# Two float32 units, a second layer five steps behind, and paired weight splits in a recurrent and expert kernel

### Which function is being tuned?

```python
def step(h_prev, xw_t):
    h_next = jnp.tanh(xw_t + h_prev @ Wh)      # x_t @ Wx + b comes in as xw_t
    return (h_next, h_next)
...
x = x + L0(x, cond)          # recurrent layer one, h0 = cond
x = x + L1(x, cond)          # recurrent layer two, h0 = cond
...
for e in range(E):           # E = 4, D = 128, H = 512
    h = gelu(x @ ew1[e] + eb1[e])
    y = h @ ew2[e] + eb2[e]
    out = out + w_be[:, e][:, None, None] * mask[e][None, :, None] * y
shared = gelu(x @ sw1 + sb1) @ sw2 + sb2
x = x + out + shared
...
x = x + ((x * ys[:, None, :]) @ weight) * d[:, None, :]
```

### What does the change do?

The second recurrent layer follows the first by five steps, and everything placed relative to it moves one step forward. The first two units, shared expert steps 0 to 3 and expert 0 steps 0 to 7, use the plain float32 weights, x2T and hidden blocks in one plain matmul in place of the three of fp32r, and their hidden blocks are not split. The weight splits stand at steps 13, 15, ... 31, the two of an expert two steps apart, in the order shared, 3, 1, 0, 2.

```diff
@@ -14,7 +14,7 @@
 SHARED = E
 
 
-LAG = 6
+LAG = 5
 STEPS = T + LAG
 G = 4
 FILL0 = LAG + 5
@@ -43,13 +43,16 @@
 WEIGHT_ORDER = [SHARED, 0, 3, 1, 2]
 
 X_CHUNKS = [(0, 1, 0, None), (1, 2, 1, 1), (2, 4, 2, 3), (4, 8, 0, 5)]
-SPLIT_STEP = {SHARED: (7, 10), 0: (13, 16), 3: (19, 21), 1: (25, 28), 2: (31, 34)}
+SPLIT_ORDER = [SHARED, 3, 1, 0, 2]
+SPLIT_STEP = {SHARED: (13, 15), 3: (17, 19), 1: (21, 23), 0: (25, 27), 2: (29, 31)}
 
 
 WARM_START, WARM_WAIT = 7, 2
 WARM_STEP = [2] * 2 + [1] * 14
 SMALL_END = FILL0 + 2 * AHEAD + 1
 PSUM_FROM = 15
+PLAIN_UNITS = 2
+PLAIN = PLAIN_UNITS * NB
 
 
 NEWTON = 3
@@ -175,7 +178,7 @@
 
         early_units = [u for u in routed_units if end_step(u) < GATE_END]
         late_units = [u for u in routed_units if end_step(u) >= GATE_END]
-        weight_rank = {e: i for i, e in enumerate(WEIGHT_ORDER)}
+        weight_rank = {e: i for i, e in enumerate(SPLIT_ORDER)}
 
         def gelu_out(k, n):
             return hid[:, k % HB, 0:n] if k < PSUM_FROM else hid_ps[k % HPS][:, 0:n]
@@ -311,7 +314,10 @@
                 e, j, _, n = block(k)
                 act.wait_ge(hid_mm, k + 1)
                 if HB <= k < PSUM_FROM:
-                    act.wait_ge(hid_ready, k - HB + 1)
+                    if k - HB < PLAIN:
+                        act.wait_ge(down_done, k - HB + 1)
+                    else:
+                        act.wait_ge(hid_ready, k - HB - PLAIN + 1)
                 nc.scalar.activation(gelu_out(k, n), hid_ps[k % HPS][:, 0:n], ACT.Gelu_apprx_tanh,
                                      bias=bias_col[:, e * NB + j:e * NB + j + 1]).then_inc(hid_act, 1)
                 if k >= PSUM_FROM:
@@ -446,12 +452,14 @@
 
             def hidden_split(k):
                 n = block(k)[3]
+                if k < PLAIN:
+                    return
                 dve.wait_ge(hid_act, k + 1)
                 if k >= HB:
                     dve.wait_ge(down_done, k - HB + 1)
                 if k < PSUM_FROM:
                     nc.vector.tensor_copy(hid_hi[:, k % HB, 0:n], gelu_out(k, n)).then_inc(hid_top, 1)
-                    dve.wait_ge(hid_top, k + 1)
+                    dve.wait_ge(hid_top, k - PLAIN + 1)
                 else:
                     dve.wait_ge(hid_top_act, k - PSUM_FROM + 1)
                 nc.vector.tensor_tensor(hid_lo[:, k % HB, 0:n], gelu_out(k, n),
@@ -578,7 +586,7 @@
                     gate_inputs()
                 if s == 15:
                     mod_out()
-                for e in WEIGHT_ORDER:
+                for e in SPLIT_ORDER:
                     if SPLIT_STEP[e][0] == s:
                         split_up(e)
                     if SPLIT_STEP[e][1] == s:
@@ -672,15 +680,23 @@
             def up(k):
                 e, j, c0, n = block(k)
                 if k % NB == 0:
-                    pe.wait_ge(up_ready, weight_rank[e] + 1)
-                    pe.wait_ge(x2_ready, (UNITS[k // NB][2] + G - 1) // G)
+                    quads = (UNITS[k // NB][2] + G - 1) // G
+                    if k < PLAIN:
+                        pe.wait_ge(up_in[e], 16)
+                        pe.wait_ge(x2_sum, quads)
+                    else:
+                        pe.wait_ge(up_ready, weight_rank[e] + 1)
+                        pe.wait_ge(x2_ready, quads)
                 if k >= HPS:
                     if k - HPS < PSUM_FROM:
                         pe.wait_ge(hid_act, k - HPS + 1)
                     else:
-                        pe.wait_ge(hid_ready, k - HPS + 1)
+                        pe.wait_ge(hid_ready, k - HPS - PLAIN + 1)
                 w = slice(j * P, (j + 1) * P)
                 o = hid_ps[k % HPS][:, 0:n]
+                if k < PLAIN:
+                    nc.tensor.matmul(o, up_raw[:, e, w], x2T[:, c0:c0 + n], start=True, stop=True).then_inc(hid_mm, 1)
+                    return
                 nc.tensor.matmul(o, up_hi[:, e, w], x2_hi[:, c0:c0 + n], start=True, stop=False)
                 nc.tensor.matmul(o, up_hi[:, e, w], x2_lo[:, c0:c0 + n], start=False, stop=False)
                 nc.tensor.matmul(o, up_lo[:, e, w], x2_hi[:, c0:c0 + n], start=False, stop=True).then_inc(hid_mm, 1)
@@ -689,15 +705,22 @@
                 e, j, _, n = block(k)
                 u = k // NB
                 if j == 0:
-                    pe.wait_ge(dn_ready, weight_rank[e] + 1)
+                    if k < PLAIN:
+                        pe.wait_ge(dn_in[e], 16)
+                    else:
+                        pe.wait_ge(dn_ready, weight_rank[e] + 1)
                     if u - 2 in shared_units:
                         pe.wait_ge(mix_init, shared_units.index(u - 2) + 1)
                     elif u - 2 in early_units:
                         pe.wait_ge(y_out, early_units.index(u - 2) + 1)
                     elif u >= 2:
                         pe.wait_ge(wy_ready, late_units.index(u - 2) + 1)
-                pe.wait_ge(hid_ready, k + 1)
                 o = y_ps[u % 2][:, 0:n]
+                if k < PLAIN:
+                    pe.wait_ge(hid_act, k + 1)
+                    nc.tensor.matmul(o, dn_raw[:, e, j, :], hid[:, k % HB, 0:n], start=j == 0, stop=j == NB - 1).then_inc(down_done, 1)
+                    return
+                pe.wait_ge(hid_ready, k - PLAIN + 1)
                 h_hi, h_lo = hid_hi[:, k % HB, 0:n], hid_lo[:, k % HB, 0:n]
                 nc.tensor.matmul(o, dn_hi[:, e, j, :], h_hi, start=j == 0, stop=False)
                 nc.tensor.matmul(o, dn_lo[:, e, j, :], h_hi, start=False, stop=False)
```

### What does the profiler show before the change?

How to read it: one execution, slowest core, us unless ns; L and a number is a source line. 1 busy time by engine, 2 the same in 40 slices (tenths; PEclk the granted TensorE clock), 3 DMA queues, 4 the chain that set the end, 5 groups by cost and what they waited for, 6 DMA issues and landing times.

```text
span 94.9 us, 1679 instructions
## 1 busy us (share of the span) xinstructions
PE 86.4 (91%) x531; PEld 72.4 (76%) x531; DVE 67.7 (71%) x193; ACT 60.6 (64%) x150; POOL 18.7 (20%) x33
## 2 busy tenths in 40 slices
PE   5998999989999899999989999999999999999710
PEld 2354867878999899778678888787888899999700
DVE  0124479999999999999998698964764849678330
ACT  0423355647777577745758998898998989944000
POOL 4970000000000000000000000089350414663200
PEclk9999999999999999999999999999999999999996
DMA  0576999000000000000000000000000000000221
GB/s 12 173 188 193 317 309 282 15 0 3 0 0 3 0 7 0 0 0 0 0 0 0 0 0 10 0 0 0 0 0 0 0 0 0 7 3 22 80 73 46
DMA packets 6247, 4.14 MB, mean 44 GB/s; under 512 B 516, under 2 KB 5567, under 8 KB 6239
## 3 DMA queue, kind: packets, MB, share of 16 engines
q1 hardware_dynamic: 5862, 3.82, 13.5%
q0 software_dynamic: 192, 0.14, 0.6%
q10 hardware_dynamic: 184, 0.08, 0.3%
HBM read 3.52 MB, written 0.52 MB: 43 GB/s over the span
## 4 chain that ended last, share of the span: by engine, by line
PE 60%; DVE 22%; issue 9%; ACT 3%; POOLq 1%; POOL 1%; DVEq 0%
PE y_ps L702 7%; PE hid_ps L684 7%; PE y_ps L703 7%; PE y_ps L704 7%; PE hid_ps L685 6%; PE hid_ps L686 6%; PE y_ps L613 6%; PE rnn_ps L652 4%; DVE hid_hi L453 3%; DVE hid_lo L457 2%; DVE x2T L434 2%; PE rnn_ps L716 2%; PE rnn_ps L669 2%; DVE sums L444 2%; DVE x1T L425 2%
## 5 line engine op out<-in xcount | busy, mean ns | idle before, releaser
L457 DVE TENSOR_TENSOR hid_lo<-hid_ps,hid_hi 128x512 fp32r<-128x512 f32 (+4 forms) x33 | 18.7, 575 | 9.9 <-ACT hid_hi L320 9.6
L315 ACT ACTIVATE hid_ps<-hid_ps,bias_col 128x512 f32<-128x512 f32 (+4 forms) x33 | 18.8, 570 | 4.8 <-PE hid_ps L686 3.5
L684 PE MATMUL hid_ps<-x_hi,up_hi 128*128 128x512 f32 (+5 forms) x48 | 17.4, 363 | 0.1
L320 ACT ACTIVATE hid_hi<-hid_ps 128x512 fp32r<-128x512 f32 (+4 forms) x33 | 16.7, 507 | 1.1
L702 PE MATMUL y_ps<-hid_hi,dn_hi 128*128 128x512 f32 (+5 forms) x48 | 17.2, 359 | 0.0
L685 PE MATMUL hid_ps<-x_lo,up_hi 128*128 128x512 f32 (+5 forms) x48 | 16.3, 340 | 0.0
L686 PE MATMUL hid_ps<-x_hi,up_lo 128*128 128x512 f32 (+5 forms) x48 | 16.2, 339 | 0.0
L704 PE MATMUL y_ps<-hid_lo,dn_hi 128*128 128x512 f32 (+5 forms) x48 | 16.2, 338 | 0.0
L703 PE MATMUL y_ps<-hid_hi,dn_lo 128*128 128x512 f32 (+5 forms) x48 | 16.2, 338 | 0.0
L304 ACT ACTIVATE h<-rnn_ps,cond_col 128x32 f32<-128x32 f32 x32 | 9.1, 286 | 10.3 <-PE rnn_ps L652 10.1
L669 PE MATMUL rnn_ps<-h,wh_sb 128*128 128x32 f32 x64 | 11.7, 265 | 0.5 <-ACT h L308 0.4
(11 more groups left out here) (124 smaller groups left out, 127.4 us busy)
## 6 DMA issues: line engine op xcount, KB each, us to landing
up_raw<-in_L_cond_ew SPq DMA_DIRECT2D x4, 256.0 KB, 4.9
dn_raw<-in_L_cond_ew SPq DMA_DIRECT2D x4, 256.0 KB, 5.2
out<-o_sb SPq DMA_DIRECT2D x7, 64.0 KB
x_tok<-in_x SPq DMA_DIRECT2D x4, 96.0 KB, 2.8
up_raw<-in_L_cond_sw SPq DMA_DIRECT2D x1, 256.0 KB, 2.6
dn_raw<-in_L_cond_sw SPq DMA_DIRECT2D x1, 256.0 KB, 2.9
x_tok<-in_x SPq DMA_DIRECT2D x2, 64.0 KB
wh_sb<-in_L_cond_Wh SPq DMA_DIRECT2D x2, 64.0 KB, 2.7
```

Source lines behind the costliest of these rows:

```text
L315: nc.scalar.activation(gelu_out(k, n), hid_ps[k % HPS][:, 0:n], ACT.Gelu_apprx_tanh, bias=bias_col[:, e * NB + j:e * NB + j + 1]).then_inc ...
L320: nc.scalar.activation(hid_hi[:, k % HB, 0:n], gelu_out(k, n), ACT.Identity).then_inc(hid_top_act, 1)
L457: nc.vector.tensor_tensor(hid_lo[:, k % HB, 0:n], gelu_out(k, n), hid_hi[:, k % HB, 0:n].bitcast(f32), ALU.subtract).then_inc(hid_ready, 1)
L684: nc.tensor.matmul(o, up_hi[:, e, w], x2_hi[:, c0:c0 + n], start=True, stop=False)
```

### What were the times without the change?

| | before |
|---|---|
| time, median of 3 runs | 97.31 us (97.13 to 111.09) |
| the profiled execution, its own time | 96.71 us |
| its span in the profile | 94.9 us |
| mean granted TensorE clock | 0.992 |
| PE, DVE, ACT, POOL busy | 86.4, 67.7, 60.6, 18.7 us |

### Did it help?

The edit saved 0.8% of the run time.

| | before | after |
|---|---|---|
| time, median | 97.26 us (18 runs) | 96.52 us (95.91 to 96.98, 18 runs) |
| ratio, 95% interval | | 0.992 (0.990 to 0.994) |
| the profiled execution, its own time | 96.71 us | 96.82 us |
| its span | 94.9 us | 95.0 us |
| PE, DVE, ACT, POOL busy | 86.4, 67.7, 60.6, 18.7 us | 87.2, 64.4, 60.3, 18.7 us |

The kernel became 0.7 us faster, where 2.6 us were forecast. Some executions of the kernel before run with TensorE's granted clock at half for a part of the span (107 to 111 us), and the ratio leaves them out.

A forecast was written before the change was run, and what follows sets the result against it. The prediction took VectorE to bound the kernel from the first fill work to the gate, with TensorE close behind and busy without a gap after it. Sum: 97.3 - 2.6 - 0.4 + 0.6 = 94.7 us, range 93.2 to 96.4.

The forecast's parts named there:

- VectorE relieved: Before the gate, eight hidden-block splits leave VectorE, and 2.6 us of TensorE's stalls come back.
- earlier start: With the lag at five the fill starts one step of about 0.8 us earlier; recurrent matmuls remain, so worth 0.4 us.
- bunched splits: Ten weight splits in steps 13 to 31 meet 384-column blocks from step 25; second-layer sums lose slack: costs 0.6 us.
- VectorE's saving: Eight hidden-block splits off VectorE: 4 x 0.68 + 4 x 0.48 = 4.6 us, not all of which comes back.
- plain blocks: First two units on TensorE: two plain passes replace three fp32r, cheaper at 128 columns, dearer at 256; together zero.
- The rival: Bunched splits delay VectorE at odd steps; eight x1T waits of 0.5 us and dearer 256-column plain blocks eat gains: 98.6 us.

The follow-up runs named there:

- the split moved as well: The kernel before with lag five and the second shared-weight split moved from step 10 to 12: 98.4 us in one run, 110.45 to 112.45 us in three.

### Why the prediction of 94.7 us was wrong

The forecast was 97.3 - 2.6 (VectorE relieved) - 0.4 (an earlier start) + 0.6 (bunched splits) = 94.7 us; measured were 96.52 us against 97.26, ratio 0.992 (0.990 to 0.994). The main cause of the small gain is that the lag of five gives back most of what the rest of the change brings: with only the lag set back to six the changed kernel took 94.91 us, ratio 0.979 (0.973 to 0.984). In what follows the stretch is the time from the first recurrent matmul to the projection's last matmuls that read xs, 83.20 us before and 82.81 us after; it leaves out a start that varies by 0.6 us.

- The earlier start by the lag of five, put at -0.4 us: this is the step that failed. It counted an expert fill that starts one step earlier, less the recurrent matmuls of that step, and not where the x matmuls (one of 128 columns for each layer, every fourth step) would stand against the up and down blocks. Measured, the lag of five costs 1.6 us: the stretch is 82.81 us with five and 81.18 us with six. The first expert block did come 0.56 us earlier (10.35 against 10.91 us from the first recurrent matmul), but the thirteenth came 1.62 us later (35.28 against 33.66 us). In a step behind an up block TensorE waits for a tanh that ScalarE does behind the gelu, 0.47 us at 256 columns, and in that hole an x matmul is free. With a lag of six both layers' x matmuls use it; in the changed kernel the five of the first layer miss it and lose 0.24 to 0.30 us each, 1.35 us in sum. That and the remaining 0.83 us, less the 0.56 us of head start, are the 1.62 us. Of the 0.83 us, 0.43 lie where TensorE waits 0.31 us for x1T, which has one step of slack less than with six, so slack is a part, but the smaller one. The other 0.40 us is not itemised.
- Three kernels that differ in the lag alone, with the fill at the same step, took 96.69 us with five, 94.91 with six and 96.18 with seven. Seven has more slack than six, so slack cannot be what six has over seven. Four steps of the recurrence took 4.00, 3.78 and 4.00 us. With seven the missed holes come to 0.82 us; another 0.7 us is lost where the second layer ends and the gate follows, and its cause stays open.
- VectorE relieved, put at -2.6 us: the mechanism was right, the size was not. With the eight hidden blocks taken off VectorE, their low part left out as zeros and TensorE's matmuls unchanged, the kernel took 96.07 us, a gain of 1.2 us (ratio 0.987, 0.982 to 0.991). VectorE's saving was put too high, 4.6 us where its busy time fell by 3.3 us (67.7 to 64.4 us in the changed kernel), and so was the share that TensorE would return. VectorE did work without a recorded wait, but TensorE was recorded idle for only 1.89 us between 16.3 and 47.8 us, and what came back was two of its waits: one for x1T at 31 us (that step went from 1.55 to 1.03 us) and one of the gate for the sums at 47 us (0.49 us less).
- The bunched splits, put at +0.6 us: wrong in sign. Moving the splits of the shared weights out of steps 7 and 10 removed a stand of 1.1 us for x1T at step 14; with plain units alone the stretch was 82.23 us, with the splits moved as well 81.18 us.
- The plain blocks, put at zero on TensorE: borne out. The stretch was 82.23 us with plain units and 82.11 us with three fp32r passes kept and VectorE relieved. In the timeline an up block of 256 columns takes 0.51 us to the next matmul in plain float32 and 0.43 us in three passes, one of 128 columns 0.22 and 0.36 us.
- Relief and splits together were forecast at -2.0 us and brought -2.0 us of the stretch (83.20 to 81.18). That is luck: the one was put 1.5 us too high and the other 1.7 us too low, and the lag is what is left.
- The rival, eight waits of 0.5 us for x1T and 98.6 us: one such wait of 0.31 us was there. It looked for the loss in the splits and x1T, and most of it was in the place of the x matmuls. Without the plain units and the moved splits the lag of five was ruinous all the same: alone, it took 112.5 us. TensorE stood 1.7 us for x1T, and its granted clock went from 1.00 to 0.50 for some 35 us.

That the lag of five raises the time against a lag of six is shown by one factor changed at a time. What each x matmul out of place costs is read from the timelines of three kernels with an odd lag (0.24 to 0.30 us, 0.22 to 0.23 us and 0.13 to 0.23 us). No run changed the order of gelu and tanh on ScalarE, so that the hole comes from that order is read from the timelines and not shown by a run.

### What carries over to other kernels?

When two recurrences are interleaved with filler work on fixed steps, a shift by one step changes which filler each rare operation meets: look for the step in which the bounding engine waits anyhow, and keep the rare operations there, before counting the steps that a shorter lag saves. Before an engine with a full row is relieved, list the waits of its consumer: here two of them held nearly all of the 1.1 us that the stretch became shorter. With the lag changed alone, a stand of 1.7 us on TensorE went with a clock at half and 15 us more; so long a stand is worth removing though the runs do not show what sets the fall off.

### What did the runs show of the hardware?

TensorE's clock fell to half and stayed there. With the lag at five alone the granted clock was 1.00 up to 19.5 us, fell to 0.50 within a stand of TensorE from 19.5 to 21.2 us, and was 0.50 from 22 to 56 us. From 22 to 50 us TensorE was recorded busy for 28.00 of the 28.00 us, with 131 matmul records, most of them of 32 to 256 columns. The clock rose between 57 and 58 us, when the first layer had ended and blocks of 384 and 512 columns ran between the second layer's recurrent matmuls. The Trainium skill, "TensorE: Matmul & The Clock Gate", section "Part 1: The HAM clock gate", says that a hardware activity monitor sets TensorE's clock by how busy the engine has been of late, 1.2 GHz being the idle state and 2.4 GHz the busy one. The fall within the 1.7 us stand agrees with it. That 28 us of a fully busy row did not bring the clock back does not, and the measurement decides: here a row that is busy in the profile was not enough.

The fall differed from run to run of one kernel. It came in all four runs of the lag at five alone (a stand of 1.7 us in the traced run), in three of four with the split moved as well (0.7 us), in three of four of the plain units alone (1.1 us, in the traced run, which kept its clock), and in five of 44 of the kernel before (up to 0.5 us). It came in none of the 18 of the changed kernel, the ten with its fill one step later, the four with a lag of six, the four with a lag of seven, and the four with VectorE relieved, whose trace has one stand of 0.5 us. With the split moved the clock fell more than 2 us behind the stand, while TensorE was recorded busy; what set that fall off is not shown.

The start varies as well. The same warm-up matmuls took 0.60 us in one execution and 1.03 us in another, and the first recurrent matmul came at 5.28 or 5.87 us, 0.6 us apart, nearly as much as the change itself is worth.
